# Four fused layers on eight cores: norms per token, chosen tokens alone in the feed-forward layers, output projections inside the last head pair

### What does this kernel compute?

```python
# per sequence: T = 2048 tokens, D = 1024, 16 heads of 64, hidden 4096
x = layernorm(x + attention(x))        # causal, ALiBi slopes, softmax, @ Wo + bo
x = layernorm(x + ffn0(x))
x = layernorm(x + rwkv_mix(x))
x = layernorm(x + ffn1(x))

def ffn0(x):                            # mixture of depths, k = 1024
    top_scores, top_idx = top_k(x @ w_router, k)
    processed = gelu(x[top_idx] @ W1 + b1) @ W2 + b2
    return x.at[top_idx].add(sigmoid(top_scores)[:, None] * processed)

def rwkv_mix(x):
    xx = x shifted by one token         # xk, xv, xr: x * mix + xx * (1 - mix)
    k, v, sr = xk @ Wk.T, xv @ Wv.T, sigmoid(xr @ Wr.T)
    return (sr * wkv(-exp(time_decay), time_first, k, v)) @ Wo.T   # scan over tokens

def ffn1(x):                            # k = 1024, strictly above the k-th largest
    weights = x @ w_r + b_r
    selected = weights > top_k(weights, k)[0][-1]
    return where(selected[:, None], gelu(x @ W1 + b1) @ W2 + b2, x)
```

### What does the change do?

The activations now lie token-major in HBM (rows of 1024 features), and 128 tokens are one tile.

- Attention: the exponentials of a step without a bias are one instruction for both heads. Half of the value projections move to the fifth head pair. The output projection works per tile with the context as stationary operand, in two halves of 512 features; 24 of the 32 halves run inside the steps of the last head pair.
- Norm: the addition of the residual sums a row by its accumulator, ScalarE sums its squares, VectorE multiplies it with the router's weights, and two factors per token give norm and score.
- Choice: each tile's scores are compared with those of the tiles before it, small matmuls count the columns, and a token's rank follows. One-hot matrices and matmuls turn the ranks into a list of 1024 tokens; the first 512 places are filled from the first twelve tiles (at least 256 of them by rank among these), the rest when all scores are known.
- Feed-forward: the 1024 rows are gathered by indirect DMA with a cast, turned by DMA transposes and multiplied; W1 and W2 pass once, W1 in eight resident buffers that W2 takes over. The result comes out token-major, is normed, and is scattered by indirect DMA. All rows that were not chosen get a factor alone, in a pass over all 16 tiles.
- Mix: the input is read by DMA transposes from a bf16 copy; all four weight matrices are resident. The sigmoid is written with exponentials and logarithms, whose negative sum with the denominator's logarithm goes through one exponential; five PSUM banks rotate through the projections; the output projection runs per tile inside the units.

The diff, cut to its core (the lines that are taken away are those of the functions above; waits within one engine are mostly left out):

```diff
+IN_LOOP = 24
+WO_AT = {k: (H // 2 - 1) * STEPS + 10 + math.ceil(k * 29 / IN_LOOP) for k in range(IN_LOOP)}
...
+        for kk in at_step(n, 0):
...
+            wo_half(e, k, 0, kk)
+            if kk % 2 == 1 and kk // 2 >= 6:
+                count(e, k, 0, kk // 2 - 5)
...
+def wo_half(e, k, l, kk):
+    s, i, h = k.s, kk // 2, kk % 2
+    if l == 0:
+        if kk == 0:
+            e.wait_ge(s.wo_in, 16)
+        if h == 0 and i % 4 == 0:
+            e.wait_ge(s.normed, 2 * ((H // 2 - 1) * NTT + i // 4 + 1))
+        if kk < IN_LOOP:
+            if kk > 0:
+                e.wait_ge(s.wo_ev, kk)
+        elif kk < IN_LOOP + 4:
+            e.wait_ge(s.exp_done, NSTEP)
+        else:
+            e.wait_ge(s.wo_ev, kk - 3)
+    else:
+        if kk == 0:
+            e.wait_ge(s.ot_in, 16)
+        if h == 0 and i % 4 == 0:
+            e.wait_ge(s.y_g, 8 * (i // 4 + 1))
+        if kk < 2:
+            e.wait_ge(s.d_ev, 16)
+        elif kk < 24:
+            e.wait_ge(s.wo_ev, 32 + kk - 1)
+        elif kk >= 28:
+            e.wait_ge(s.wo_ev, 32 + kk - 3)
+    for c in range(NC):
+        if l == 0:
+            lhs, rhs = k.CTX[c][:, i * 128:(i + 1) * 128], k.WO
+        else:
+            q = c * 512 + (i % 4) * 128
+            lhs, rhs = k.RWK[(i // 4) % 2][:, q:q + 128], k.OTB
+        mm = e.matmul(k.P[wo_bank(l, kk)], lhs, rhs[:, c * 1024 + h * 512:c * 1024 + h * 512 + 512],
+                      start=(c == 0), stop=(c == NC - 1))
+    mm.then_inc(s.wo_mm, 1)
+def count(e, k, l, i):
+    s = k.s
+    e.wait_ge(s.g_cmp, NT * l + i + 1)
+    for j in range(i):
+        mm = e.matmul(k.CNT[:, j:j + 1], k.G[i % 2][:, 128 * j:128 * j + 128], k.ONE,
+                      start=(i == 1 and j == 0), stop=False, skip_group_check=True)
+    mm.then_inc(s.cnt_mm, 1)
...
+def slot_mm(e, k, l, b, j):
+    s = k.s
+    o = 28 * l + 12 * b + j
+    e.wait_ge(s.oh_done, o + 1)
+    for q in range(4):
+        mm = e.matmul(k.SLOT[b][:, 2 * q:2 * q + 2], k.OH[o % 2][:, 128 * q:128 * q + 128], k.IDP[:, j, :],
+                      start=False, stop=False, skip_group_check=True)
+    mm.then_inc(s.oh_mm, 1)
+def rows_tail_tensor(e, k, l):
+    q0 = IN_LOOP // 2 if l == 0 else 11
+    counts = {12: (7, 8), 13: (9, 10), 14: (11,)} if l == 0 else {12: (9,), 13: (10,), 14: (11,)}
+    for q in range(q0, NT):
+        wo_half(e, k, l, 2 * q)
+        wo_half(e, k, l, 2 * q + 1)
+        for i in counts.get(q, ()):
+            count(e, k, l, i)
+    for j in range(12):
+        slot_mm(e, k, l, 0, j)
...
+                elif lo == 0:
+                    ac = e.activation(pb, sl, AF.Exp, scale=0.125)
                 else:
+                    ac = e.activation(pb.rearrange("p (a b) -> p a b", a=2)[:, :, lo:512],
+                                      sl.rearrange("p (a b) -> p a b", a=2)[:, :, lo:512], AF.Exp, scale=0.125)
...
+def row_square(e, k, l, i):
+    s = k.s
+    b = xs_no(l, i)[0]
+    e.wait_ge(s.wo_ev, 32 * l + 2 * i + 2)
+    e.activation(k.JA, k.XS[l][b][:, 0:D], AF.Square, accum_out=k.QS[:, i:i + 1]).then_inc(s.sq_done, 1)
...
+def row_norm_gpsimd(e, k, i):
+    s = k.s
+    x = k.XS[0][xs_no(0, i)[0]]
+    e.wait_ge(s.scored, i + 1)
+    e.tensor_scalar(x[:, 0:D], x[:, 0:D], k.RR[:, i:i + 1], k.NM[:, i:i + 1], ALU.mult, ALU.add)
+    e.tensor_copy(x[:, D:XW], k.SC[:, i:i + 1].to_broadcast([128, 4])).then_inc(s.x1_n, 1)
...
+def row_add(e, k, l, kk):
+    s, i, h = k.s, kk // 2, kk % 2
+    b, times = xs_no(l, i)
+    x = k.XS[l][b][:, h * 512:h * 512 + 512]
+    if h == 0:
+        e.wait_ge(s[f"xs{b}_in"], 16 * times)
+    e.wait_ge(s.wo_mm, 32 * l + kk + 1)
+    e.scalar_tensor_tensor(x, k.P[wo_bank(l, kk)], 1.0, x, ALU.mult, ALU.add,
+                           accum_out=(k.S0 if h == 0 else k.S1)[:, i:i + 1]).then_inc(s.wo_ev, 1)
+def row_dot(e, k, l, i):
+    s = k.s
+    e.wait_ge(s.wo_ev, 32 * l + 2 * i + 2)
...
+    k.junk_at = k.dot_at = k.v(e.scalar_tensor_tensor(k.JV, k.XS[l][xs_no(l, i)[0]][:, 0:D], 1.0, k.WRB, ALU.mult, ALU.mult,
+                                          accum_out=k.AW[:, i:i + 1]))
...
+def row_compare(e, k, l, i):
+    s = k.s
+    me = k.SC[:, i:i + 1]
+    e.wait_ge(s.r0_in if i % 2 == 0 else s.r1_in, 16 * (8 * l + i // 2 + 1))
+    if i >= 3:
+        e.wait_ge(s.cnt_mm, cnt_no(l, i - 2))
...
+    e.tensor_scalar(k.JV[:, 0:128], k.R[:, 128 * i:128 * i + 128], me, None, ALU.is_gt, ALU.add,
+                    accum_out=k.DG[:, i:i + 1])
+    k.junk_at = k.v(e.scalar_tensor_tensor(k.JV[:, 128:256], k.R[:, 128 * i:128 * i + 128], me, k.TRIL,
+                                           ALU.is_equal, ALU.mult, accum_out=k.DE[:, i:i + 1]))
+    g = k.G[i % 2]
+    if i > 12:
+        e.tensor_scalar(g[:, 1536:128 * i], k.R[:, 1536:128 * i], me, None, ALU.is_ge, ALU.add,
+                        accum_out=k.CB_[:, i:i + 1])
+    if i > 0:
+        w = 128 * min(i, 12)
+        e.tensor_scalar(g[:, 0:w], k.R[:, 0:w], me, None, ALU.is_ge, ALU.add,
+                        accum_out=k.CA[:, i:i + 1]).then_inc(s.g_cmp, 1)
+    else:
+        e.memset(k.CA[:, 0:1], 0.0).then_inc(s.g_cmp, 1)
...
+def one_hot(e, k, l, b, j):
+    s = k.s
+    o = 28 * l + 12 * b + j
+    if o >= 2:
+        e.wait_ge(s.oh_mm, o - 1)
+    e.tensor_scalar(k.OH[o % 2], k.IOTA, (k.RK if b else k.RA)[:, j:j + 1], None,
+                    ALU.is_equal).then_inc(s.oh_done, 1)
+def slot_ids(e, k, l, b):
+    s = k.s
+    e.wait_ge(s.oh_mm, 28 * l + (28 if b else 12))
+    t = k.v(e.tensor_copy(k.SL8, k.SLOT[b]))
...
+    pair = k.SL8.rearrange("p (q a) -> p q a", a=2)
+    f = k.IDF[:, 4 * b:4 * b + 4]
+    t = k.v(e.scalar_tensor_tensor(f, pair[:, :, 1], 128.0, pair[:, :, 0], ALU.mult, ALU.add))
...
+    e.tensor_copy(k.IDI[:, 4 * b:4 * b + 4], f).then_inc(s.id_v, 1)
...
+def turn_rows(e, k, l, b):
+    s = k.s
+    for q in range(4):
+        e.wait_ge(s[f"xg{q}_in"], 16 * (2 * l + b + 1))
+        e.dma_start_transpose(out=k.XTS[l][b].rearrange("p (c t) -> p c t", t=512)[:, :, 128 * q:128 * q + 128],
+                              in_=k.XGS[l][q]).then_inc(s.xt_in, 16)
...
+def ffn_tensor(e, k, l):
+    s, P = k.s, k.P
+    e.wait_ge(s.wo_ev, 32 * (l + 1))
+    def up(b, hc):
+        i = 64 * l + 32 * b + hc
+        if hc == 0:
+            e.wait_ge(s.xt_in, 64 * (2 * l + b + 1))
+        if b == 0 and hc % 4 == 0:
+            e.wait_ge(s[f"w{hc // 4}_in"], w_in(l, False, hc // 4))
+        if i >= 4:
+            e.wait_ge(s.h_done, i - 3)
+        w, q = k.W[hc // 4], (hc % 4) * 1024
+        for c in range(NC):
+            mm = e.matmul(P[i % 4], w[:, q + c * 128:q + c * 128 + 128],
+                          k.XTS[l][b][:, c * 512:c * 512 + 512], start=(c == 0), stop=(c == NC - 1))
+        mm.then_inc(s.a_mm, 1)
+    def down(j, hc, h):
+        if j == 0 and h == 0 and hc % 4 == 0:
+            g = hc // 4
+            e.wait_ge(s[f"wx{g}_in"] if g < 2 else s[f"w{g - 2}_in"], 16 * (l + 1) if g < 2 else w_in(l, True, g))
+        if hc == 0:
+            d = 16 * l + 2 * j + h
+            if d >= 4:
+                e.wait_ge(s.d_ev, d - 3)
+            e.matmul(P[4 + 2 * (j % 2) + h], k.ONES[0:2, :], k.B2HL[:, h * 512:h * 512 + 512],
+                     start=True, stop=False)
+        g = hc // 4
+        w = k.WX[g] if g < 2 else k.W[g - 2]
+        mm = e.matmul(P[4 + 2 * (j % 2) + h], k.HB[j // 4][:, hc * 512 + (j % 4) * 128:hc * 512 + (j % 4) * 128 + 128],
+                      w[:, (hc % 4) * 1024 + h * 512:(hc % 4) * 1024 + h * 512 + 512],
+                      start=False, stop=(hc == FC - 1))
+        if hc == FC - 1:
+            mm.then_inc(s.d_mm, 1)
+    for hc in range(FC):
+        up(0, hc)
+        if hc in (1, 3, 5, 7):
+            count(e, k, l, 12 + hc // 2)
+        if 10 <= hc < 18:
+            slot_mm(e, k, l, 1, 2 * (hc - 10))
+            slot_mm(e, k, l, 1, 2 * (hc - 10) + 1)
+    for hc in range(FC):
+        up(1, hc)
+    e.wait_ge(s.h_done, 64 * l + 64)
...
+    e.wait_ge(s.id_v, 2 * l + 2)
+    for hc in range(FC):
+        down(0, hc, 0)
+        down(0, hc, 1)
+    for j in range(1, 8):
+        for h in range(2):
+            for hc in range(FC):
+                down(j, hc, h)
...
+        e.wait_ge(s.d_ev, 2 * n + 2)
+        e.activation(k.JA, x[:, 0:D], AF.Square, accum_out=k.QS[:, j:j + 1]).then_inc(s.y_sq, 1)
...
+        for h in range(2):
+            e.wait_ge(s.d_mm, 2 * n + h + 1)
+            e.scalar_tensor_tensor(x[:, h * 512:h * 512 + 512], P[4 + 2 * (j % 2) + h], w if l == 0 else 1.0,
+                                   x[:, h * 512:h * 512 + 512], ALU.mult, ALU.add,
+                                   accum_out=(k.S0 if h == 0 else k.S1)[:, j:j + 1]).then_inc(s.d_ev, 1)
...
+def gather_slots(e, k, l, b):
+    s = k.s
+    e.wait_ge(s.id_v, 2 * l + b + 1)
+    stored(e, k, l, 11 if b == 0 else 15)
+    if b == 1:
+        e.wait_ge(s.xt_in, 64 * (2 * l + 1))
+    for q in range(4):
```

(259 more changed lines are left out.)

1541 lines of the change are left out of this document (711 added, 830 removed).

### Where does the old version spend its time?

One profiled execution on the slowest core, in us unless ns is written; L12 is line 12 of the kernel. 1 busy time (PEld: TensorE's weight loads), 2 busy tenths in 40 slices (PEclk: granted clock), 3 DMA queues, 4 the chain that ended last, 5 costly groups with the idle time before them and its releaser, 6 DMA issues.

```text
span 3066.4 us, 25611 instructions; the slowest of 8 cores (3049.1 to 3066.4 us)
## 1 busy us (share of the span) xinstructions
PE 1945.4 (63%) x7838; PEld 736.8 (24%) x7838; DVE 1073.1 (35%) x1648; ACT 864.4 (28%) x1434; POOL 538.0 (18%) x556
## 2 busy tenths in 40 slices
PE   6988888626858686774135364634268695958630
PEld 2322222202323232331012121211023242423200
DVE  2333433672210000005785564445622102010165
ACT  4688886111202020111114232432111020202020
POOL 0000000150000000002662332212500000000034
PEclk9999999858879798986567686876689797989865
DMA  6110202007589898982170110110076898979712
GB/s 100 32 31 8 69 1 42 1 0 124 99 139 168 135 169 132 164 139 50 18 112 21 38 35 23 33 38 14 0 124 115 142 169 141 170 135 167 135 21 110
DMA packets 51203, 257.83 MB, mean 84 GB/s; under 512 B 4801, under 2 KB 17410, under 8 KB 23554
## 3 DMA queue, kind: packets, MB, share of 16 engines
q0 software_dynamic: 35264, 222.35, 43.6%
q1 hardware_dynamic: 15810, 33.85, 3.4%
HBM read 470.07 MB, written 12.60 MB: 157 GB/s over the span
## 4 chain that ended last, share of the span: by engine, by line
PE 39%; DMA 24%; DVE 19%; issue 7%; ACT 6%; POOL 4%; DVEq 0%; ACTq 0%; POOLq 0%; SPq 0%
PE P L713 10%; PE SL L730 10%; DMA F0W1B<-W1g 7%; DMA F1W1B<-W1g 5%; PE CX L318 5%; DMA F0W2B<-W2g 4%; DMA F1W2B<-W2g 3%; PE P L278 3%; PE SL L300 3%; DVE XR L592 2%; PE P L1007 2%; PE P L284 2%; DMA rt_bf<-RTh 2%; DVE XB L594 1%; DVE Ab L1117 1%
## 5 line engine op out<-in xcount | busy, mean ns | idle before, releaser
L784 ACT ACTIVATE HB<-P,CP 128x512 bf16<-128x512 f32 x256 | 175.8, 687 | 1028.1 <-PE P L713 1028.0
L730 PE MATMUL SL<-HB,F0W2B 128*128 128x512 bf16 x896 | 265.7, 441 | 122.2 <-DMA F0W2B<-W2g 100.1
L730 PE MATMUL SL<-HB,F1W2B 128*128 128x512 bf16 x896 | 262.8, 437 | 121.2 <-DMA F1W2B<-W2g 88.4
L713 PE MATMUL P<-XB,F1W1B 128*128 128x512 bf16 x1024 | 256.4, 397 | 41.8 <-DMA F1W1B<-W1g 40.9
L713 PE MATMUL P<-XB,F0W1B 128*128 128x512 bf16 x1024 | 251.3, 391 | 47.2 <-DMA F0W1B<-W1g 47.2
L865 DVE SCALAR_TENSOR_TENSOR F0T<-SL,CP,GBF 128x512 f32<-128x512 f32 x28 | 21.0, 750 | 550.6 <-PE CX L730 331.7
L994 PE MATMUL SL<-XB,KTA 128*128 128x512 bf16 x256 | 86.1, 496 | 190.7 <-ACT EKb L1036 137.2
L870 DVE SCALAR_TENSOR_TENSOR F1T<-SL,CP,XR 128x512 f32<-128x512 f32 x28 | 21.0, 750 | 519.8 <-PE CX L730 320.6
L397 ACT ACTIVATE PBt<-SL 128x512 bf16<-128x512 f32 (+3 forms) x400 | 179.4, 533 | 32.9 <-PE SL L300 31.9
L278 PE MATMUL P<-XB,WQK 128*128 128x512 bf16 x512 | 158.1, 398 | 18.0 <-DMA XB<-xT 18.0
L730 PEld LDWEIGHTS SL<-HB,F0W2B 128*128 128x128 bf16 x896 | 95.2, 109 | 268.2 <-issue 196.8
(11 more groups left out here) (283 smaller groups left out, 2823.9 us busy)
## 6 DMA issues: line engine op xcount, KB each, us to landing
F0W2B<-W2g POOLq DMA_DIRECT2D x64, 1024.0 KB, 10.8
F1W2B<-W2g POOLq DMA_DIRECT2D x64, 1024.0 KB, 10.2
F0W1B<-W1g POOLq DMA_DIRECT2D x32, 1024.0 KB, 14.1
F1W1B<-W1g POOLq DMA_DIRECT2D x32, 1024.0 KB, 13.4
XR<-xT SPq DMA_DIRECT2D x8, 1024.0 KB, 12.0
RTA<-rt_bf SPq DMA_DIRECT2D x32, 256.0 KB, 2.8
OTB<-ot_bf SPq DMA_DIRECT2D x8, 1024.0 KB, 6.1
yT<-XR SPq DMA_DIRECT2D x8, 1024.0 KB, 12.4
```

The lines of the kernel that those rows point to most:

```text
L713: mm = e.matmul(P[6 + hc % 2][:], b[:, q + c * 128:q + c * 128 + 128], k.XB[c][:, tt * 512:tt * 512 + 512], start=(c == 0), stop=(c == NC ...
L730: mm = e.matmul(P[bank][:], b[:, q + oc * 128:q + oc * 128 + 128], m.HB[:, hc * 512:hc * 512 + 512], start=(hc == 0), stop=(hc == FC - 1))
L784: e.activation(m.HB[:, hc * 512:hc * 512 + 512], P[6 + hc % 2][:], act, bias=k.CP[:, b1 + hc:b1 + hc + 1], scale=1.0).then_inc(s.h_done, 1)
```

### How long did it take before?

| what | value |
|---|---|
| median of 3 runs | 3065.96 us (3064.46 to 3068.05) |
| profiled execution | 3067.99 us, span of its slowest core 3066.4 us |
| busy | PE 1945.4, DVE 1073.1, ACT 864.4, POOL 538.0 us |
| attention up to the output projection | 0 to 516 us |
| mix waits for its weights | 1506 to 1586 us |
| norm and router ahead of the second feed-forward layer | 2100 to 2228 us |
| second feed-forward layer | 2228 to 2932 us, 2079 matmuls, PE busy 521.56 us |
| chain of waits, largest parts | W1 and W2 matmuls 10% each, loads of W1 and W2 of both layers 19% together |
| moved by the DMA engines | 257.83 MB, 84 GB/s mean |
| one load of a sixteenth of both matrices, issue to landing | 10.2 to 14.1 us (median by matrix and layer) |

### What did the forecast say?

It took the time to lie in successive stages, fed matmuls bounding the feed-forward layers and VectorE the mix: 500 + 207 + 385 + 545 = 1637, plus 43 for unpriced transfers, gave 1680 us, range 1560 to 1860.

### Faster or slower?

Faster: a run takes 27.6% less time than it did.

The changed kernel takes 2229.28 us in the median, before 3067.26; the ratio is 0.7243, 95% interval 0.7223 to 0.7262. It is much faster, but 549 us above the forecast of 1680 and far outside its range.

A forecast was written before the change was run, and what follows sets the result against it.

The forecast's parts named there:

- two tails of the last tiles: Norm, count, rank, gather and turn of the last tiles, after attention and after the mix: 75 us each.
- unpriced transfers: Indirect loads and DMA transposes, which the earlier profile's rows do not price: 43 us added.
- attention with most of the output projection: Attention with output projection, 572 us before: joined exponentials and earlier start save some, VectorE's work on twelve tiles costs some; 545.
- first feed-forward layer: 1024 matmuls at 216 ns, 221 us, plus 30 for late weights; both layers together from 1418 to 500 us.
- to the first projection of the mix: Stretch from the first feed-forward layer to the mix's first projection: 45 us.
- mix: Token mix of 32 units: 514 us before, 385 with units overlapped and VectorE setting the pace.
- end: Stretch at the end of the kernel: 12 us.
- 30 more for weights that come late: In each feed-forward layer, 30 us added for weights of the second matrix that come late.
- 12 us a unit: VectorE's work per mix unit: two scans, two mixes, subtraction, product, two sums, a third of a tile's norm and count.
- The other side: Slower case: about 100 indirect or transposing transfers take some 15 us more each, in sequence; about 3150 us, slower chance 0.015.

### Why was the prediction wrong?

The direction was right and the size was not: 1680 us forecast, 2229.28 measured. The step that failed is the pricing of transfers and of the waits behind them. The prediction put each of the two tails of the last tiles (norm, count, rank, gather, turn) at 75 us, counted from the engines' work, and gave all unpriced transfers together 43 us; the tails took 204 and 218 us, and attention, whose last steps share the queue with the first tail, 687 instead of 545. A second term was put at nothing: the pass over the rows not chosen.

The terms of the forecast beside the profiled cores (us; a tail begins with the last matmul of attention, or of the mix's projections):

| stretch | forecast | changed kernel | with scores stored as rows |
|---|---|---|---|
| attention with most of the output projection | 545 | 687 | 575 |
| first tail | 75 | 204 | 116 |
| first feed-forward layer | 250 | 318 | 325 |
| to the first projection of the mix | 45 | 40 | 38 |
| mix | 385 | 409 | 342 |
| second tail | 75 | 218 | 109 |
| second feed-forward layer | 250 | 333 | 329 |
| end | 12 | 18 | 18 |
| held for unpriced transfers | 43 | | |
| sum | 1680 | 2227 | 1852 |

**Main cause of the miss: the store of the scores.** Each tile's 128 scores lie one to a partition and go to HBM as 128 pieces of 4 bytes. Such a store lands after 16.7 us (median of 32), and the 514 KB row stores behind it after 20.4, against 6.4 once the scores are stored as four pieces of 128 bytes. With that alone (and its waits adapted) the kernel took 1853.45 us instead of 2229.28. From the start of the output projection to the first up-projection took 415 us with 4-byte pieces and 215 with 128-byte pieces, and the mix (from some 10 us after its first projection) with its tail 615 and 441. That the pieces do it, and not their number or the waiting alone, is shown by two more runs on the repaired kernel: an extra, unread store of 128 pieces of 4 bytes per tile took it to 2160.64 us, one of 128 pieces of 128 bytes left it at 1816.86. Whether it is the size of a piece or that such pieces lie side by side in HBM was not tried. Reading the scores of the first layer one tile later, with the 4-byte pieces kept, gained 50 us.

The Trainium skill ("DMA: Bandwidth & Descriptors", section "Queues, rings and completion order") says that a semaphore increment lands only after every earlier write of the same DMA engine. By that, transfers behind a slow store report late, whoever waits for it; the trace agrees, with 22.5 us for a row store behind 4-byte pieces and 5.1 behind 128-byte ones, though it can't tell a late report from late data. The same page of the Trainium skill ("Specifications") gives 512 bytes as the least transfer for line rate, with a read-modify-write below it; of the two sizes run here, 128 bytes show no loss in the kernel's time and 4 bytes a heavy one.

**Feed-forward layers: rate right, waits misnamed.** A layer was forecast at 250 us: its matmuls at the rate of a stage that is never short of weights, and 30 more for weights that come late. From first up-projection to last matmul the layers took 318 and 333 us. The rate held (32 matmuls of the second matrix in 7.01 us, 219 ns each, where 216 was forecast). The waits were not for weights: in the first layer 38.6 us for the second half of the gathered rows and 42.3 us for a bias, both held back by the pass over the rows not chosen, parts of which SyncE and VectorE carry out in program order ahead of them. With the pass left out of the second layer, on the kernel with scores as rows, both waits were gone there and the layer took 235 us instead of 329. The pass was named in the description of the change, and the prediction never priced it: 94 us in that layer. Moving the bias and the turning ahead of most of it, in the unchanged new kernel, gave back 28 and 39 us; VectorE's own share of the pass still came first.

**Mix: right engine, unit sized too high.** VectorE was forecast to set the pace, with 12 us a unit. While hardly any output projections run in it, VectorE is busy for 125 of 130 us, and the units follow every 9.1 us. Later in the same stage the scores' round trip slows it; with scores as rows the mix took 342 us, under the 385 forecast, and its tail 109, over the 75.

**Attention and tails.** Attention with the output projection was put at 545 us and took 687; its last steps are interleaved with additions that wait for late rows. With scores as rows it took 575. Of the 30 us too many, part goes to the load of the projection's weights (22 us on the chain); the rest was not taken apart. The tails too stay above 75 us there, at 116 and 109.

**The other side, named in part.** The prediction saw the danger in indirect loads and DMA transposes with somebody waiting. Most of them stayed cheap (transposes of the mix land after 2.8 us, scatters after 3.4 to 3.6), and the costliest transfers were the smallest and plainest. But the gather and turn ahead of a layer are not cheap: with scores as rows TensorE still stands 53.6 and 48.1 us for the first half of the turned rows, and the chain ahead of the first layer runs through these transposes (L922 issues them; start, duration):

```profile
656.69 17.43 SPq L922
674.22 7.83 SPq L922
682.49 7.87 DMA XTA<-XG
```

What is left of the miss: 1853 us is what the kernel takes without the 4-byte pieces, and the pass costs 94 us in the layer where it was removed; twice that (an estimate, as the first layer shows the same two waits) leaves 1665, close to the forecast of 1680. This closeness is partly luck, and single runs of the kernel with scores as rows lie up to 37 us apart. Attention and the tails still took 105 us more than their terms, and the mix (43 less), the layers without the pass (235 where 250 were forecast) and the 43 us held for unpriced transfers make up for it.

### What carries over to other kernels?

Price a transfer by the size of its pieces before its bytes: one column of f32 over 128 partitions is 128 pieces of 4 bytes, took 16.7 us here, and delays what is queued around it; a 32 by 32 turn on VectorE first, so that the store has four pieces, took 376 us off the kernel. A pass that nobody waits for still sits in program order ahead of something that somebody does wait for: put it behind the transfers and evictions that the next stage needs. And when an engine-bound estimate says 75 us for a tail, walk through the queue that feeds it, wait by wait, as one walks through an engine.

### What did the runs show of the hardware?

- 128 pieces of 4 bytes to HBM land after 16.7 us; 32 such stores added to the kernel with scores as rows, unread and not waited for in the loop, cost 344 us against the same number with 128-byte pieces (2160.64 and 1816.86 us).
- Two scans of the same shape on VectorE (128x512, f32) took 2.18 and 1.27 us in the same unit of the mix:

```profile
L1358 DVE TENSOR_TENSOR_SCAN AB<-STATS,EK 128x512 f32<-128x512 f32 x13 | 28.3, 2180 | 0.0
...
L1368 DVE TENSOR_TENSOR_SCAN AB<-STATS,EKV 128x512 f32<-128x512 f32 x12 | 15.3, 1274 | 0.0
```

  Before, both took 1.28 us. The long scan is the one right behind the interpolation for a later unit; in the last eight units, which have none ahead of it, the same line takes 1.28 us too. The cause was not tried.
